# Five row slots for the key table, the identity as a transfer of its own, and x behind context chunk 3

## Chip, cores and metric

The kernel runs on all 8 cores of one Trainium2 chip, one batch element per core, with no exchange between cores. The metric is the device time in microseconds of the slowest core, and the figure for a kernel is the median of its runs.

## What is computed

Per batch element: `x` is 224 x 1024, the context is 750 x 1024. The part of the reference that the change touches:

```python
kv_c = kv @ W_kvc                     # 750 x 256
k_rope = _rope(kv_c @ W_kr, lk)       # 750 x 64
q_c = _layernorm(x) @ W_dq            # 224 x 384
```

Behind it come the queries (`q_c @ W_uq`, `q_c @ W_qr` with a rotation), attention of each query to at most nine keys around its own segment id (`good = (k_ids <= qs) & (k_ids >= qs - LOOKBACK)`), the value and output projections, a residual, a second layer norm, a product with binarized weights and a second residual. Everything is float32; where TensorE works on rounded operands, each is split in a high and a low part.

## The kernel before

The program is written out by hand for the five engines and the DMA queues, with a semaphore for every hand-over; nothing is scheduled by a tool, so the order in the code is the order on each engine. Each engine runs its own list in order, and an instruction that waits holds back all that stands behind it.

**Table stage.** The 750 context rows are cut in 6 chunks of 125. For chunk `c`, TensorE accumulates 8 products of the context chunk with `W_kvc` (L1046) in PSUM bank 6 or 7. ScalarE copies the result twice: whole (L480, `ROW_F`) and rounded (L485, `ROW`); VectorE writes the rounding rest behind it (L772). TensorE turns the whole copy with the identity matrix (`turn_rows`, L1022), ScalarE copies that (L489, `ROW_T`), TensorE makes the key part for rotation from it (`rope_rows`, L1032), VectorE multiplies by cosine and sine (`row_rotate`, L762) and GpSimd adds (L384, `ROPE`). Two stores from ScalarE's queue (`store_rows`, L465 and L466) write the 125 finished rows to `key_table` in DRAM. TensorE's list interleaves the chunks: after product 2 of chunk `c` stands `turn_rows(c - 1)`, after product 6 `rope_rows(c - 1)`, after product 7 `mean_part(c - 1)` (L1011, L1012: column sums of the rows).

`ROW` and `ROPE` have two slots, used in turn. From chunk 2 on L485 and L384 wait until the stores of the chunk before last have landed:

```python
if c >= 2:
    act.wait_ge(row_dma[e], 32 * (c // 2))
    act.wait_ge(S["mean_mm"], c - 1)
act.activation(ROW[0:CK, e, 0:KVC], ...)       # L485
act.wait_ge(S["row_t_mm"], c + 1)
act.activation(ROW_T, ...)                     # L489
```

**Beside it: layer norm of x and the indices.** GpSimd sums x over its eight parts (`x_sums`, L368 to L372); after chunk 3 TensorE takes the mean from that sum (L1057) and spreads the segment ids (L1060); VectorE subtracts the mean in five groups (`norm_center`, L665), builds the window mask (`window_mask`, L727 to L739) and the key indices (`key_index`, L712 to L719); ScalarE squares (L455) and VectorE sums the squares (`norm_sqsum`, L675 to L679).

**dq stage.** TensorE multiplies the centered x by `W_dq`: 3 column blocks `m` of 8 products (L1076). Before block 0 it waits for all five groups of `norm_center` and for `row_rotate(4)` (semaphore `row_rt` at 5), whose PSUM bank the block takes over. Inside block 0 stand `turn_rows(5)` and `rope_rows(5)`. Before block 1 it waits for the indices, for `norm_sqsum` and for `row_rotate(5)`, and multiplies the sum of squares for the variance (L1070). The reciprocal deviation then scales the result on VectorE (L684 to L692, L789), and the queries follow (L1113).

**Queues.** SyncE's queue loads `W_kvc`, context chunks 1 and 2, x, the tables for masks, context chunk 3, constants, chunks 4 and 5, and then all weights in units of 192 or 256 KB through a ring of 8 slots: unit `u` is issued once unit `u - 8` is used (`w_used`, L307). ScalarE's queue loads chunk 0, `W_kr`, then one block of constants (L472: identity, ones, and the cosines and sines of the context rows). L474 rounds the identity and L475 the ones; both stand in ScalarE's list ahead of the first copy of chunk 0. GpSimd gathers table rows by index from the query stage on (L390), once every store and `norm_sqsum` are done.

The functions that the diff touches:

Of the kernel before, what the change touches and what calls it, by code (L numbers as in the profile page):

```python
# [143 lines left out]
def program(nc, x, ctx, seg, segg, kvc, kr, dq, uq, uk, qr, uv, wo, ff, ffn, bias, cst, pre, out):  # L144
# [5 lines left out]
    with es:  # L150
# [63 lines left out]
        ROPE = R4F[:, o:o + 2 * HI].rearrange("p (b n) -> p b n", b=2)  # L214
        ROW = R4[:, o + 2 * HI:o + 2 * TW].rearrange("p (b n) -> p b n", b=2)
        MEAN_ROPE, MEAN = R4F[0:1, o + 2 * TW:o + 2 * TW + HI], R4[0:1, o + 2 * TW + HI:o + 3 * TW]
        RT = R4F[:, o + 3 * TW:o + 3 * TW + 4 * R].rearrange("p (b w n) -> p b w n", b=2, w=2)
        o += 3 * TW + 4 * R
# [76 lines left out]
        def _(sp):  # L295
# [3 lines left out]
            for i in range(FIRST):  # L299
                n = KD // FIRST * KVC  # L300
                sp.dma_start(KVW_F[:, n * i:n * (i + 1)], kvc[:, n * i:n * (i + 1)]).then_inc(kvc_dma[i], 16)
# [41 lines left out]
        def _(pool):  # L343
# [22 lines left out]
            def x_sums():  # L366
                pool.wait_ge(x_dma, 32)
                pool.tensor_tensor(XSUM, X[:, 0:4, :], X[:, 4:8, :], ALU.add).then_inc(S["x_chain"], 1)  # L368
                pool.wait_ge(S["x_chain"], 1)
                pool.tensor_tensor(XSUM[:, 0:2, :], XSUM[:, 0:2, :], XSUM[:, 2:4, :], ALU.add).then_inc(S["x_chain"], 1)  # L370
                pool.wait_ge(S["x_chain"], 2)
                pool.tensor_tensor(XSUM[:, 0, :], XSUM[:, 0, :], XSUM[:, 1, :], ALU.add).then_inc(S["x_sum"], 1)  # L372
# [992 lines left out]
```

## Time and profile before

| | us |
|---|---|
| median of 3 runs | 250.59 |
| the three runs | 250.59, 252.69, 246.87 |
| the profiled execution, own time | 246.75 |
| its span (slowest core, 6) | 244.9 |
| spans of the 8 cores | 236.7 to 244.9 |
| TensorE busy | 204.6 (84%) |
| VectorE busy | 144.2 (59%) |
| ScalarE busy | 111.1 (45%) |
| GpSimd busy | 87.4 (36%) |

The profile is one execution, read on its slowest core; times inside it count from the first instruction of that core. The execution's own time is 1.85 us above the span. The granted clock is TensorE's: 1.00 stands for 2.4 GHz and 0.50 for 1.2 GHz. "PEld" is TensorE's weight load, which overlaps its products; "ACTq" and "SPq" are the instructions that issue transfers. An idle time before an instruction stands in brackets with what ended it; "issue" is a wait for which the profile has no releaser.

### The profile page before, as it was taken

The page shows a single profiled execution, that of the slowest core. Times are in us where ns is not written, and L with a number is a line of the kernel's source. Part 1 is how long each engine was busy: PE and PEld are TensorE (multiplying, and loading weights), DVE is VectorE, ACT ScalarE, POOL GpSimd, SP SyncE. Part 2 cuts the span into 40 slices and gives each one's busy share as a digit, 9 for nine tenths or more (in the row PEclk, how much of TensorE's full clock was granted, in tenths as well). Part 3 has the DMA queues.
Part 4 walks back from the last instruction along what each step waited for, and adds up shares of the span by engine and source line. Part 5 has one row for each costly group of instructions (what it writes and reads, how often), then busy time and mean ns, then how long its engine had stood idle before and what let it go on. Part 6 is the DMA issues. An engine that isn't in the chain of part 4 may idle for free.

```text
span 244.9 us, 3840 instructions; the slowest of 8 cores (236.7 to 244.9 us)
## 1 busy us (share of the span) xinstructions
PE 204.6 (84%) x1312; PEld 188.0 (77%) x1312; DVE 144.2 (59%) x331; ACT 111.1 (45%) x271; POOL 87.4 (36%) x89
## 2 busy tenths in 40 slices
PE   0849649879989988968899997689997889897994
PEld 0638437679989978957898997489996689796993
DVE  0001034456258829663477778935645699996776
ACT  1021021434245635684788887725334454231560
POOL 9706100000265627537993000002424365520313
PEclk9999977979999999999999999958999979999999
DMA  6999721215699997965123252214689999900004
GB/s 145 287 313 311 255 72 33 72 33 169 192 232 270 263 311 223 246 232 159 55 54 123 86 174 86 88 43 130 171 236 308 301 321 300 337 5 0 3 3 150
DMA packets 20473, 41.55 MB, mean 170 GB/s; under 512 B 2440, under 2 KB 8055, under 8 KB 20454
## 3 DMA queue, kind: packets, MB, share of 16 engines
q1 hardware_dynamic: 16746, 33.23, 44.1%
q0 software_dynamic: 1280, 5.24, 8.0%
q10 hardware_dynamic: 2428, 2.83, 4.2%
q8 instruction: 11, 0.18, 0.3%
q14 instruction: 8, 0.07, 0.1%
HBM read 38.46 MB, written 2.84 MB: 169 GB/s over the span
## 4 chain that ended last, share of the span: by engine, by line
PE 42%; DVE 22%; DMA 18%; issue 10%; ACT 4%; POOL 2%; ACTq 1%; POOLq 0%
PE ps L1046 7%; PE ps L1247 5%; DMA consts<-in_cst 5%; DMA w_raw<-in_uk 5%; PE ps L1076 4%; DMA w_raw<-in_wo 4%; PE ps L1113 4%; DMA gathered_split<-key_table,idx 3%; PE ps L990 3%; DVE probs_t L887 3%; PE ps L988 3%; PE ps L989 3%; PE ps L1248 3%; DVE split L893 3%; DVE split L941 2%
## 5 line engine op out<-in xcount | busy, mean ns | idle before, releaser
L355 POOL TENSOR_TENSOR w_low<-w_raw,w_high 128x512 fp32r<-128x512 f32 x32 | 42.8, 1339 | 84.8 <-ACT w_high L444 84.0
L1247 PE MATMUL ps<-heads_split,w_high 128*128 128x448 f32 x128 | 42.9, 389 | 4.4 <-POOL w_low L355 3.6
L1248 PE MATMUL ps<-heads_split,w_low 128*128 128x224 f32 x128 | 34.7, 271 | 0.0
L1046 PE MATMUL ps<-split_f 128*125 128x256 f32 x96 | 27.5, 427 | 7.9 <-DMA split_f<-in_ctx 7.9
L1247 PEld LDWEIGHTS ps<-heads_split,w_high 128*128 128x128 f32 x128 | 24.9, 194 | 8.0 <-POOL w_low L355 4.7
L444 ACT ACTIVATE w_high<-w_raw 128x512 fp32r<-128x512 f32 x24 | 15.1, 630 | 33.7 <-DMA w_raw<-in_wo 23.8
L1113 PE MATMUL ps<-parts,w_raw 128*128 128x224 f32 x144 | 28.6, 353 | 0.0
L1046 PEld LDWEIGHTS ps<-split_f 128*125 128x125 f32 x96 | 18.9, 212 | 11.3 <-DMA split_f<-in_kvc 7.2
L1113 PEld LDWEIGHTS ps<-parts,w_raw 128*128 128x128 f32 x144 | 26.6, 190 | 0.1
L1248 PEld LDWEIGHTS ps<-heads_split,w_low 128*128 128x128 f32 x128 | 25.3, 198 | 0.0
L772 DVE TENSOR_TENSOR parts_split<-ps,parts_split 125x256 fp32r<-125x256 f32 x6 | 2.5, 425 | 32.6 <-ACT parts_split L485 32.6
L384 POOL TENSOR_TENSOR parts<-parts 125x64 f32<-125x64 f32 x12 | 3.6, 321 | 38.7 <-DVE parts L762 38.7
L390 POOL DMA_INDIRECT gathered_split<-key_table,idx x16 | 15.6, 975 | 3.9 <-issue 3.1
L649 DVE TENSOR_TENSOR w_low<-w_raw,w_high 128x512 fp32r<-128x512 f32 x16 | 16.2, 1010 | 0.5
L1285 PE MATMUL ps<-gathered_split,split 128*128 128x224 f32 x128 | 15.1, 277 | 1.2 <-ACT gathered_split L451 1.0
L1285 PEld LDWEIGHTS ps<-gathered_split,split 128*128 128x128 f32 x128 | 14.6, 192 | 1.7 <-issue 1.3
L646 DVE CAST w_high<-w_raw 128x512 fp32r<-128x512 f32 x16 | 10.1, 633 | 9.7 <-DMA w_raw<-in_wo 9.6
L1174 PE MATMUL ps<-split,parts_split 128*128 128x224 f32 x96 | 14.8, 288 | 0.3 <-DVE split L848 0.3
L1076 PE MATMUL ps<-gathered,w_raw 128*128 128x224 f32 x48 | 11.4, 393 | 2.3 <-issue 2.3
L1174 PEld LDWEIGHTS ps<-split,parts_split 128*128 128x128 f32 x96 | 12.1, 192 | 0.6 <-DVE split L848 0.5
L887 DVE TENSOR_TENSOR probs_t<-ps,probs_t 64x112 fp32r<-64x112 f32 x32 | 8.7, 271 | 6.4 <-ACT probs_t L577 6.0
L1076 PEld LDWEIGHTS ps<-gathered,w_raw 128*128 128x128 f32 x48 | 10.0, 214 | 2.8 <-issue 2.6
(163 smaller groups left out, 490.9 us busy)
## 6 DMA issues: line engine op xcount, KB each, us to landing
w_raw<-in_wo SPq DMA_DIRECT2D x32, 256.0 KB
gathered<-in_ffn SPq DMA_DIRECT2D x8, 512.0 KB, 3.5
split_f<-in_ff SPq DMA_DIRECT2D x8, 512.0 KB, 7.6
w_raw<-in_uq SPq DMA_DIRECT2D x16, 192.0 KB
split_f<-in_ctx SPq DMA_DIRECT2D x5, 500.0 KB, 12.1
w_raw<-in_uk SPq DMA_DIRECT2D x8, 256.0 KB
w_raw<-in_uv SPq DMA_DIRECT2D x8, 256.0 KB
w_raw<-in_dq SPq DMA_DIRECT2D x6, 256.0 KB
```

The source lines that it names most:

```text
L355: pool.tensor_tensor(WLO[:, u % NW, 0:WIDTH[u]], WRAW[:, u % NW, 0:WIDTH[u]], WHI[:, u % NW, 0:WIDTH[u]].bitcast(f32), ALU.subtract).then_ ...
L390: pool.indirect_dma_start(out=G[:, t, :].bitcast(f32), out_offset=None, in_=table, in_offset=bass.IndirectOffsetOnAxis(ap=IDX[:, t:t + 1], ...
L444: act.activation(WHI[:, u % NW, 0:WIDTH[u]], WRAW[:, u % NW, 0:WIDTH[u]], ACT.Copy).then_inc(S["w_hi_act"], 1)
L649: dve.tensor_tensor(WLO[:, u % NW, 0:WIDTH[u]], WRAW[:, u % NW, 0:WIDTH[u]], WHI[:, u % NW, 0:WIDTH[u]].bitcast(f32), ALU.subtract).then_i ...
L887: ins = dve.tensor_tensor(PT[half, t % PTR, 1, :, g, :], PS[half, pt_bank(t), 0:ROWS_S].rearrange("p (h q) -> p h q", q=QG), PT[half, t % ...
L1046: last = pe.matmul(PS[0:CK, 6 + e, 0:KVC], CTX[:, c, CK * k:CK * (k + 1)], KVW[:, k, :], start=(k == 0), stop=(k == KD - 1))
L1076: last = pe.matmul(psn(qc_bank[m]), raw_tile(u, t % 4), CEN[:, k, :], start=(k == 0), stop=(k == KD - 1))
L1113: last = pe.matmul(dst, raw_tile(u, k), QCF[:, k, :], start=(k == 0), stop=(k == KC - 1))
L1174: pe.matmul(dst, KT[:, t % KTR, zk, w, :], queries, start=False, stop=False)
L1247: pe.matmul(out_, whi, x2, start=first, stop=False)
L1248: return pe.matmul(out_[:, 0:N], wlo, x2[:, 0:N], start=False, stop=final)
L1285: return pe.matmul(psn(ff_bank[m]), w, Y[:, k, z, :], start=(k == 0 and z == 0), stop=(k == KD - 1 and z == 1))
```

## The change

- `ROPE` and `ROW` get five slots each (`NR = 5`) in a region that is free until the gathers (`GF`, `GR_`, under the gathered rows). L485 and L384 now wait for a store only in chunk 5, for that of chunk 0. There are five `row_dma` semaphores.
- ScalarE's queue loads identity and ones alone, as 128 x 256 elements right behind chunk 0, then `W_kr`, then cosines and sines. L474 and `turn_rows` wait for the first of these only (`ident_dma`).
- SyncE's queue loads context chunk 3 ahead of x.
- `x_sums` moves from GpSimd to VectorE, behind `segments` in chunk 2; `window_mask(0)` moves from chunk 2 to chunk 3, ahead of `norm_center`.
- `row_rotate(5)` moves ahead of `norm_sqsum(0)`.
- The wait for all groups of `norm_center` ahead of dq becomes one wait for each group, at the product that first reads it.
- The waits for `W_kvc` and chunk 0 share a semaphore for each quarter.

```diff
+NR = 5
...
-        ROPE = R4F[:, o:o + 2 * HI].rearrange("p (b n) -> p b n", b=2)
-        ROW = R4[:, o + 2 * HI:o + 2 * TW].rearrange("p (b n) -> p b n", b=2)
+        ROPE = GF[:, 0:NR * HI].rearrange("p (b n) -> p b n", b=NR)
+        ROW = GR_[:, NR * HI:NR * TW].rearrange("p (b n) -> p b n", b=NR)
...
             ctx_load(1)
             ctx_load(2)
+            ctx_load(3)
             for h in range(2):
                 part = slice(HALF_M * N * h, HALF_M * N * (h + 1))
                 sp.dma_start(X[:, :, :].rearrange("p k n -> p (k n)")[:, part], x[:, part]).then_inc(x_dma, 16)
...
-            ctx_load(3)
...
                 pool.wait_ge(S["row_rt"], c + 1)
-                if c >= 2:
-                    pool.wait_ge(row_dma[e], 32 * (c // 2))
+                if c >= NR:
+                    pool.wait_ge(row_dma[c % NR], 32 * (c // NR))
...
-                if c == 0:
-                    x_sums()
...
+            act.dma_start(C[:, 0:C_KCS], cst[:, 0:C_KCS]).then_inc(ident_dma, 16)
             act.dma_start(KR_F[:, :], kr).then_inc(kr_dma, 16)
-            act.dma_start(C[:, 0:C_QC], cst[:, 0:C_QC]).then_inc(table_dma, 16)
-            act.wait_ge(table_dma, 16)
+            act.dma_start(C[:, C_KCS:C_QC], cst[:, C_KCS:C_QC]).then_inc(table_dma, 16)
+            act.wait_ge(ident_dma, 16)
             act.activation(IDENT_R[:, :], IDENT, ACT.Copy).then_inc(S["perm_ready"], 1)
...
-                if c >= 2:
-
-                    act.wait_ge(row_dma[e], 32 * (c // 2))
-                    act.wait_ge(S["mean_mm"], c - 1)
-                act.activation(ROW[0:CK, e, 0:KVC], PS[0:CK, 6 + e, 0:KVC], ACT.Copy).then_inc(S["row_hi"], 1)
+                if c >= NR:
+
+                    act.wait_ge(row_dma[c % NR], 32 * (c // NR))
+                    act.wait_ge(S["mean_mm"], c - NR + 1)
+                act.activation(ROW[0:CK, c % NR, 0:KVC], PS[0:CK, 6 + e, 0:KVC], ACT.Copy).then_inc(S["row_hi"], 1)
...
+            def x_sums():
+                dve.wait_ge(x_dma, 32)
+                dve.tensor_tensor(XSUM, X[:, 0:4, :], X[:, 4:8, :], ALU.add).then_inc(S["x_chain"], 1)
...
                 if c == 2:
                     segments()
+                    x_sums()
+                if c == 3:
                     window_mask(0)
-                if c == 3:
                     for i in range(NG):
                         norm_center(0, i, 2)
                 if c == 4:
                     window_mask(1)
                     key_index()
+            row_rotate(NC - 1)
             norm_sqsum(0)
-            row_rotate(NC - 1)
             norm_rstd(0)
...
-                pe.wait_ge(table_dma, 16)
+                pe.wait_ge(ident_dma, 16)
                 pe.wait_ge(S["row_full"], c + 1)
...
-            pe.wait_ge(S["ln_sub"], NG)
             for m in range(KC):
...
                 for k in range(KD):
+                    if m == 0 and k in [a for a, _ in NORM]:
+                        pe.wait_ge(S["ln_sub"], [a for a, _ in NORM].index(k) + 1)
```

How the lists move, at the places that matter. ScalarE at the start of the program, before (each row is an instruction with the tiles it writes and reads, and the semaphores that it waits for):

```order
L470 DMA split_f<-in_ctx 128x250 x4
L471 DMA kr_sb<-in_kr 128x128
L472 DMA consts<-in_cst 128x640
L474 ACT_TABLE_LOAD
L474 ACTIVATE ident_r<-consts 128x128 [waits table_dma]
L475 ACTIVATE one_r<-consts 128x2
L480 ACTIVATE parts<-ps 125x256 [waits tab_mm]
```

and in the changed kernel, whose line numbers differ by a few:

```order
L462 DMA split_f<-in_ctx 128x250 x4
L463 DMA consts<-in_cst 128x256
L464 DMA kr_sb<-in_kr 128x128
L465 DMA consts<-in_cst 128x384
L467 ACT_TABLE_LOAD
L467 ACTIVATE ident_r<-consts 128x128 [waits ident_dma]
L468 ACTIVATE one_r<-consts 128x2
L473 ACTIVATE parts<-ps 125x256 [waits tab_mm]
```

The constants come in two transfers around `W_kr`, and the first copy of chunk 0 stands behind a wait for the smaller one.

ScalarE from the store of chunk 0 to that of chunk 1, before:

```order
L465 DMA key_table<-parts_split 125x512 [waits row_rope,row_lo]
L466 DMA key_table<-parts 125x128
L480 ACTIVATE parts<-ps 125x256 [waits tab_mm]
L485 ACTIVATE parts_split<-ps 125x256 [waits mean_mm,row_dma0]
L489 ACTIVATE parts<-ps 128x250 [waits rope_mm,row_t_mm]
L465 DMA key_table<-parts_split 125x512 [waits row_rope,row_lo]
```

and now:

```order
L457 DMA key_table<-gathered_split 125x512 [waits row_rope,row_lo]
L458 DMA key_table<-gathered 125x128
L473 ACTIVATE parts<-ps 125x256 [waits tab_mm]
L478 ACTIVATE gathered_split<-ps 125x256
L482 ACTIVATE parts<-ps 128x250 [waits rope_mm,row_t_mm]
L457 DMA key_table<-gathered_split 125x512 [waits row_rope,row_lo]
```

The rounded copy of chunk 2 no longer waits for the store of chunk 0.

VectorE from the rest of chunk 5 (`row_lo`) on, before:

```order
L772 TENSOR_TENSOR parts_split<-ps,parts_split 125x256 [waits row_hi]
L675 TENSOR_TENSOR gathered<-gathered 128x896 [waits ln_sq]
L677 TENSOR_TENSOR gathered<-gathered 128x448 [waits ln_sqpart]
L679 TENSOR_TENSOR tmp<-gathered 128x224 [waits ln_sqpart]
L762 TENSOR_TENSOR parts<-ps,consts 125x64 [waits table_dma,row_rope,rope_mm]
L762 TENSOR_TENSOR parts<-ps,consts 125x64
```

and now:

```order
L773 TENSOR_TENSOR gathered_split<-ps,gathered_split 125x256 [waits row_hi]
L763 TENSOR_TENSOR parts<-ps,consts 125x64 [waits table_dma,row_rope,rope_mm]
L763 TENSOR_TENSOR parts<-ps,consts 125x64
L668 TENSOR_TENSOR gathered<-gathered 128x896 [waits ln_sq]
L670 TENSOR_TENSOR gathered<-gathered 128x448 [waits ln_sqpart]
L672 TENSOR_TENSOR tmp<-gathered 128x224 [waits ln_sqpart]
```

The three additions of the sum of squares now stand behind the two rotations of chunk 5, which wait for `rope_rows(5)` on TensorE.

## Rows read from the trace of the kernel before

**Rows 1.** The cores: span and mean granted TensorE clock.

```profile
core 6: 244.9 us, clock 0.958
```

**Rows 2.** Waits, 0 to 75 us: who waited for whom; total us, times, longest.

```profile
ACT parts_split L485 <- DMA key_table<-parts: 14.0, 4, 8.4
...
PE ps L1032 <- issue: 6.1, 1, 6.1
```

**Rows 3.** Timeline, 0 to 50 us: start, duration, engine, line, operation [idle <- releaser].

```profile
3.89 1.16 ACTq L472 DMA_DIRECT2D consts<-in_cst  x1
...
13.54 1.56 PE L1046 MATMUL ps<-split_f 128*125 128x256 f32 x6 [1.06 <-DMA split_f<-in_ctx]
...
16.57 0.31 ACT L474 ACTIVATE ident_r<-consts 128x128 fp32r<-128x128 f32 x1 [10.20 <-DMA consts<-in_cst]
...
17.39 0.41 PE L1022 MATMUL ps<-consts,parts 125*128 125x125 f32 x2 [2.29 <-ACT parts L480]
...
20.94 2.08 POOL L368 TENSOR_TENSOR gathered<-x_sb 128x896 f32<-128x896 f32 x1
21.12 0.42 DVE L772 TENSOR_TENSOR parts_split<-ps,parts_split 125x256 fp32r<-125x256 f32 x1 [0.82 <-ACT parts_split L485]
...
21.76 0.38 PE L1022 MATMUL ps<-consts,parts 125*128 125x125 f32 x2
...
22.79 0.51 ACTq L466 DMA_DIRECT2D key_table<-parts  x1
...
33.51 0.38 ACT L485 ACTIVATE parts_split<-ps 125x256 fp32r<-125x256 f32 x1 [8.36 <-DMA key_table<-parts]
...
36.52 0.95 PE L1057 MATMUL ps<-gathered,consts 128*128 128x224 f32 x2
...
44.88 0.38 PE L1022 MATMUL ps<-consts,parts 125*128 125x125 f32 x2
```

**Rows 4.** DMA issues: tile, queue, count, KB each, median us from issue to landing.

```profile
kr_sb<-in_kr ACTq DMA_DIRECT2D x1, 64.0 KB, 11.1
```

**Rows 5.** Core 6 by stretch: us; PE, PEld, DVE, ACT, POOL busy; clock, DMA, GB/s.

```profile
17.30:28.20 10.90, 10.81 (x58) 8.99 (x58) 1.56 (x6) 2.02 (x6) 4.98 (x7) 1.00 0.98 317
28.20:34.20 6.00, 0.01 (x1) 0.00 (x0) 0.27 (x1) 0.65 (x2) 0.00 (x0) 0.95 0.26 97
34.20:40.20 6.00, 5.93 (x17) 4.44 (x18) 3.52 (x16) 1.08 (x3) 0.60 (x2) 0.50 0.19 56
...
50.40:56.20 5.80, 5.77 (x25) 5.15 (x25) 2.79 (x6) 2.05 (x3) 0.73 (x3) 0.71 0.21 48
...
42.00:45.00 3.00, 3.00 (x19) 2.50 (x19) 0.36 (x2) 0.39 (x1) 0.60 (x2) 1.00 0.31 95
...
17.00:50.00 33.00, 24.64 (x118) 19.87 (x118) 10.39 (x41) 7.44 (x18) 6.18 (x11) 0.90 0.48 155
...
66.00:110.00 44.00, 39.35 (x255) 38.24 (x253) 30.15 (x76) 25.39 (x58) 23.38 (x23) 1.00 0.88 252
```

**Rows 6.** Timeline, 46 to 57 us: VectorE, and TensorE ahead of blocks 0 and 1.

```profile
46.16 0.42 DVE L772 TENSOR_TENSOR parts_split<-ps,parts_split 125x256 fp32r<-125x256 f32 x1 [2.75 <-ACT parts_split L485]
...
49.97 0.36 DVE L762 TENSOR_TENSOR parts<-ps,consts 125x64 f32<-125x64 f32 x2
...
50.43 2.38 PE L1076 MATMUL ps<-gathered,w_raw 128*128 128x224 f32 x6 [2.34 <-issue]
...
51.39 1.08 DVE L675 TENSOR_TENSOR gathered<-gathered 128x896 f32<-128x896 f32 x1
...
53.16 0.39 DVE L679 TENSOR_TENSOR tmp<-gathered 128x224 f32<-128x224 f32 x1
...
55.63 0.36 DVE L762 TENSOR_TENSOR parts<-ps,consts 125x64 f32<-125x64 f32 x2 [2.08 <-PE ps L1032]
...
56.13 0.62 PE L1070 MATMUL ps<-tmp,consts 128*128 128x224 f32 x2
```

**Rows 7.** The chain that ended last, in the query stage: start, us, what.

```profile
82.06 7.79 DMA w_raw<-in_uk
```

More of the change, by code:

```diff
@@ L213, in program @@
         RSP = R4[:, o + NOPE_N:o + NOPE_N + RSP_N].rearrange("p (b s n) -> p b s n", b=2, s=2)
[L214 to L218 removed]
+        ROPE = GF[:, 0:NR * HI].rearrange("p (b n) -> p b n", b=NR)
+        ROW = GR_[:, NR * HI:NR * TW].rearrange("p (b n) -> p b n", b=NR)
+        assert NR * TW <= 2 * KD * N
+        MEAN_ROPE, MEAN = R4F[0:1, o:o + HI], R4[0:1, o + HI:o + TW]
+        RT = R4F[:, o + TW:o + TW + 4 * R].rearrange("p (b w n) -> p b w n", b=2, w=2)
+        o += TW + 4 * R
         ROW_F, ROW_T = R4F[:, o:o + KVC], R4F[:, o + KVC:o + KVC + KV * CK].rearrange("p (k n) -> p k n", k=KV)
@@ L251, in program @@
         mean_dma = sem("mean_dma")
-        kvc_dma, first_dma = ([sem(f"{name}{i}") for i in range(FIRST)] for name in ("kvc_dma", "first_dma"))
+        first_dma = [sem(f"first_dma{i}") for i in range(FIRST)]
         ctx_dma = [sem(f"ctx_dma{i}") for i in range(NC)]
-        kr_dma, table_dma = sem("kr_dma"), sem("table_dma")
+        kr_dma, table_dma, ident_dma = sem("kr_dma"), sem("table_dma"), sem("ident_dma")
         w_dma = [sem(f"w_dma{i}") for i in range(NW)]
         g_dma = [sem(f"g_dma{i}") for i in range(NT)]
-        row_dma = [sem(f"row_dma{i}") for i in range(2)]
+        row_dma = [sem(f"row_dma{i}") for i in range(NR)]
         ff_dma = [sem(f"ff_dma{i}") for i in range(FF_LOADS)]
@@ L300, in _ @@
                 n = KD // FIRST * KVC
[L301 removed]
+                sp.dma_start(KVW_F[:, n * i:n * (i + 1)], kvc[:, n * i:n * (i + 1)]).then_inc(first_dma[i], 16)
             def unit(u):
@@ L363, in _ @@
             pool.memset(PT[:, :, :, :, :, :].rearrange("p b s h g q -> p (b s h g q)").bitcast(f32), 0.0).then_inc(S["pt_clear"], 1)
[L366 to L372, printed above, removed]
             for c in range(NC):
@@ L382, in _ @@
                                     for w, v in ((0, h), (1, 1 - h)))
-                    both = ROPE[0:CK, e, :].rearrange("p (a n) -> p a n", a=2)[:, :, HALF * h:HALF * (h + 1)]
+                    both = ROPE[0:CK, c % NR, :].rearrange("p (a n) -> p a n", a=2)[:, :, HALF * h:HALF * (h + 1)]
                     ins = pool.tensor_tensor(both, x_cos, x_sin, op)
                 ins.then_inc(S["row_rope"], 1)
-                if c == 0:
-                    x_sums()
             def gather(t):
@@ L395, in _ @@
                 if p == 1:
-                    for e in range(2):
-                        pool.wait_ge(row_dma[e], 32 * (NC // 2))
+                    for i in range(NR):
+                        pool.wait_ge(row_dma[i], 32 * (1 + (NC - 1 - i) // NR))
                     pool.wait_ge(mean_dma, 32)
@@ L464, in store_rows @@
                 act.wait_ge(S["row_rope"], c + 1)
-                act.dma_start(table[CK * c:CK * (c + 1), HI:TW], ROW[0:CK, c % 2, :].bitcast(f32)).then_inc(row_dma[c % 2], 16)
-                act.dma_start(table[CK * c:CK * (c + 1), 0:HI], ROPE[0:CK, c % 2, :]).then_inc(row_dma[c % 2], 16)
+                act.dma_start(table[CK * c:CK * (c + 1), HI:TW], ROW[0:CK, c % NR, :].bitcast(f32)).then_inc(row_dma[c % NR], 16)
+                act.dma_start(table[CK * c:CK * (c + 1), 0:HI], ROPE[0:CK, c % NR, :]).then_inc(row_dma[c % NR], 16)
             for i in range(FIRST):
@@ L505, in _ @@
             act.dma_start(table[MEAN_ROW:MEAN_ROW + 1, 0:HI], MEAN_ROPE).then_inc(mean_dma, 16)
-            for e in range(2):
-                act.wait_ge(row_dma[e], 32 * (NC // 2))
+            for i in range(NR):
+                act.wait_ge(row_dma[i], 32 * (1 + (NC - 1 - i) // NR))
             act.wait_ge(mean_dma, 32)
@@ L751, in window_slot @@
                     dve.tensor_copy(OH[0:QG, :], PRE[0:QG, P_OH:P_OH + GPT * ROWS_S]).then_inc(S["mask_ready"], 1)
+            def x_sums():
+                dve.wait_ge(x_dma, 32)
+                dve.tensor_tensor(XSUM, X[:, 0:4, :], X[:, 4:8, :], ALU.add).then_inc(S["x_chain"], 1)
+                dve.wait_ge(S["x_chain"], 1)
+                dve.tensor_tensor(XSUM[:, 0:2, :], XSUM[:, 0:2, :], XSUM[:, 2:4, :], ALU.add).then_inc(S["x_chain"], 1)
+                dve.wait_ge(S["x_chain"], 2)
+                dve.tensor_tensor(XSUM[:, 0, :], XSUM[:, 0, :], XSUM[:, 1, :], ALU.add).then_inc(S["x_sum"], 1)
             def row_rotate(c):
@@ L1010, in mean_part @@
                 pe.wait_ge(S["perm_ready"], 2)
-                pe.matmul(PS[0:1, 1, 0:KVC], ONE_R[0:CK, 0:1], ROW[0:CK, c % 2, 0:KVC], start=(c == 0), stop=False)
-                pe.matmul(PS[0:1, 1, 0:KVC], ONE_R[0:CK, 0:1], ROW[0:CK, c % 2, KVC:2 * KVC], start=False,
+                pe.matmul(PS[0:1, 1, 0:KVC], ONE_R[0:CK, 0:1], ROW[0:CK, c % NR, 0:KVC], start=(c == 0), stop=False)
+                pe.matmul(PS[0:1, 1, 0:KVC], ONE_R[0:CK, 0:1], ROW[0:CK, c % NR, KVC:2 * KVC], start=False,
                           stop=(c == NC - 1)).then_inc(S["mean_mm"], 1)
             def turn_rows(c):
-                pe.wait_ge(table_dma, 16)
+                pe.wait_ge(ident_dma, 16)
                 pe.wait_ge(S["row_full"], c + 1)
```

5 lines of the change are left out of this document (2 added, 3 removed).

## The prediction

> **What bounds the kernel now.** I read the cores first: core 6 ends last, at 244.9 us [rows 1]; the execution took 246.75 us, 1.85 us more than that span. Then the waits of the first 75 us. TensorE lists one wait of 6.1 us ahead of L1032, `rope_rows(2)`, and ScalarE lists 14.0 us in four waits ahead of L485 for table stores to land [rows 2]. They are one story: L485 of chunk 2 needs slot 0, whose stores were issued by 23.3 us (22.79 plus 0.51), and it starts at 33.51 [rows 3]; L489 stands behind it on ScalarE, and L1032 reads what L489 writes.
>
> The timeline then gives the pace. `turn_rows(0)` starts at 17.39 and `turn_rows(1)` at 21.76 [rows 3], so an undisturbed chunk takes 4.37 us, all of it TensorE work (10.81 busy of 10.90 us, [rows 5]). `turn_rows(4)` should follow 17.5 us after the first, but starts 27.5 us after it, at 44.88 [rows 3]. The stretches say where the rest is: TensorE does nothing from 28.2 to 34.2 us, then works for 6.0 us at a granted clock of 0.50, the 1.2 GHz level, and later runs block 0 of dq at 0.71 after an idle 2.34 us [rows 5, 6]. So the table stage is bound by TensorE, plus a wait for a buffer, plus what the clock takes back after a wait. The path to the end goes through the start of block 1 of dq, at 56.13 [rows 6]; from there on the weight ring is fed by TensorE's own progress, and I treat the rest as moved as a whole.
>
> **The start.** `turn_rows(0)` waits for L480, which stands behind L474, which waits for 640 columns of constants issued at 3.89; L474 starts at 16.57, and `turn_rows(0)` 0.82 us later [rows 3]. The identity now takes the place of `W_kr` in the queue, about 1.2 us earlier (one issue is 1.16, [rows 3]), at 2.7, with 256 of the 640 columns. If it takes as long to land as the constants did (12.7 us from 3.89 to 16.57), it is there at 15.4 and `turn_rows(0)` starts at 16.2; if as long as `W_kr` in that very place, 11.1 us [rows 4], at 13.8 and 14.6. TensorE is busy with products 0 to 2 of chunk 1 until 15.1 (13.54 plus 1.56, [rows 3]), so 15.1 is the floor. I take 15.1, by the row for the same place in the queue: a gain of 2.3 us, with 1.2 at the other end. `W_kr` and the cosines land later than before by the extra issue, and are first needed 2.0 and 2.6 us after `turn_rows(0)`; the constants as a whole were there by 16.57, so they fit with little to spare.
>
> **The slots.** With five slots nothing waits for a store before chunk 5. The removed idle time is 6.0 us and with it goes the half clock behind it: 6.0 us of work at 0.50 is 3.0 us at full level. What is next on TensorE's way is its own work: four chunks of 4.37 us to `turn_rows(4)`, and the products for mean and ids between, 0.95 us at half level for the first [rows 3], 0.75 us for both at full level by my estimate. So `turn_rows(4)` starts 18.2 us after `turn_rows(0)`. From there to where TensorE stands before dq took 3.2 us (44.88 to 50.43 less 2.34), that is 21.4. But dq waits for `row_rotate(4)`, and VectorE has the mask and index chain between: from the rest of chunk 4 at 46.16 to the end of that rotation, 49.97 plus 0.36, is 4.2 us [rows 6]. In the undisturbed chunk 1 that rest (L772, 21.12) starts 0.64 us before `turn_rows(1)` (21.76) [rows 3]; in chunk 4 it came 1.3 us after. So it is now at 17.6, the rotation ends at 21.8, and dq starts 21.9 us after `turn_rows(0)`, with a wait of 0.5 us in place of 2.34. Before it was 33.0 us (17.39 to 50.43). Gain 11.1 us, which agrees with the pieces: 6.0 idle, 3.0 half clock, 1.8 of the wait. dq starts at 37.0.
>
> **x, its sums, the mask.** The sums on VectorE cost what the additions of the same shapes cost, L675 to L679: 51.39 to 53.55, 2.2 us [rows 6]. VectorE was busy 10.39 of 33 us in this stage [rows 5]; 12.6 in 22 us still fits. They stand ahead of `row_rotate(2)`, and x must have landed: GpSimd read it at 20.94 [rows 3]; 500 KB now go first, at 317 GB/s [rows 5] 1.6 us, so 22.5 at the latest, and VectorE comes to the sums at about 15.1 plus 9 us, 24. The price is nothing, with up to 1.5 us if x is as late again. The mask part in chunk 3 also lies under TensorE's chunk. The wait for each group costs nothing and brings nothing, since all groups are centered some 5 us before dq. GpSimd is idle there.
>
> **The swap.** `norm_sqsum` (2.15 us) ran under block 0, at 51.39; `row_rotate(5)` waits for TensorE and ran at 55.63, just ahead of block 1 at 56.13 [rows 6]. Now the sums start only when the rotation is done, and block 1 waits for them: a new idle time of 2.15 us on TensorE. I charge it in full. Block 0 took 5.8 us at 0.71 [rows 5]; at full level that is 4.1. So block 1 starts at 37.0 + 4.1 + 2.15 = 43.25, against 56.13: 12.9 us earlier. The idle 2.15 us resembles the 2.34 us after which the clock fell and cost 1.7 us here; it may cost 0 to 1.7, and I take 0.8. Gain: 12.1 us, bounds 10 and 15 (the last if the swap were free).
>
> **The stores, and a rule against it.** While stores run alone (42 to 45 us) the DMA share is 0.31 of 16 engines [rows 5], and the same share is seen in the tail after 28.2 us (0.26 over 6 us), when all loads but those of these engines are done. So all stores use about five engines. In the Trainium skill, "DMA: Bandwidth & Descriptors", section "Why a DMA increments its semaphore by 16 and not by 1", says a transfer is split over the largest number of engines up to 16 that divides its partitions; for 125 that is 5, and the trace agrees with 0.31. Its section "Queues, rings and completion order" says each engine takes turns between the queues, and that stores in flight need not finish in order; by that the stores, now issued without waiting, would take turns with the weights. It gives the first rival below.
>
> Now stores 0 to 3 are issued at about 20, 25, 29 and 34 us, the first three into a full queue. On these five engines store 0 stretched the full queue's end by 5.0 us (0.26 over 6.0 us, at 0.31). Three of them add 15 us, to 43 us for the last weight loaded ahead, if they take turns; the first dq units, far ahead in that queue, are needed at 37, the last at 46. Cover enough, and I charge nothing.
>
> **Rivals.**
> Slot 0 late: if the stores in flight share their engines evenly, store 0 lands with the others, at 28.2 + 4 x 4.1 = 44.6 (a store of 312 KB takes 3.3 us at the 95 GB/s of 42 to 45 us and 5.0 us by the tail, [rows 5]; 4.1 is between). L485 of chunk 5 needs it at 36.5, and behind it L489 and `rope_rows(5)`, due at 40.2, slip to 45.5: 5.3 us, and 2.2 more for the clock after such a wait. Gain 4.6. For it: five engines only. Against it: store 0 is on its way 4 us before store 1.
> The start stays: if the identity lands where the constants landed, the first term goes. Gain 9.8. For it: the queue is full (0.98). Against it: `W_kr` landed in 11.1 us from there.
> Given back later: from 66 to 110 us the DMA share is 0.88 at 252 GB/s, gathers and weights together [rows 5], and one load of `uk` took 7.8 us on the chain [rows 7]. If some load elsewhere meets the gathers in the same way and half of such a wait is not hidden, by estimate 4 us, the gain is 8.1. Against it: every load there is released by TensorE's progress, so the pattern moves as one.
> Slower: the clock. The place is TensorE's work from the wait for the identity to the queries. Each microsecond of work at 0.50 costs 0.5 us. If the waits of 0.5 to 2 us that remain keep it at 1.2 GHz over all this stage, its 26 us of work take 52, 26 - 12 = 14 us slower than before: 263. It turns slower beyond 24 us of work at half level; the longest such stretch here is 6 us [rows 5].
>
> **How the numbers follow.** On its own execution the forecast gives 246.75 - 12.1 = 234.6. That execution is at the low end: the three runs are 250.59, 252.69 and 246.87, and the mean of all four is 249.2. I predict the time of runs, 249.2 - 12.1 = 237.1. Chances: forecast 0.66; slot 0 late 0.10 (244.6); start stays 0.08 (239.4); given back 0.12 (241.1); slower 0.04 (263). The range runs from the profiled execution with 15 us gained, 231.7, to 243.0, which leaves out the slower case, most of slot 0 late and some spread. A change of 2% is about what a measurement of this kernel can tell from none. Slot 0 late gives 1.9%, so it counts within 2% for the most part: faster 0.87, within 2% 0.09, slower 0.04.
>
> **What would show it.** Right: `turn_rows(0)` near 15.1; no wait of L485 (L478 now) for a store; a clock of 1.00 through chunks 1 to 5; dq near 37.0; an idle 2 us ahead of block 1, ended by VectorE's sums; block 1 near 43.3; the queries 12 us earlier. Wrong: a wait of ScalarE for a store in chunk 5, a wait of TensorE for context or dq units, VectorE waiting for x, or a block 1 that starts right behind block 0 (the swap free). If block 1 is 13 us earlier and the span is not, the loss lies in the query stage's loads.

## The result, and the profile after

| | before | changed |
|---|---|---|
| median of 4 runs, us | 250.0 (246.87 to 252.69) | 238.61 (236.32 to 251.25) |
| ratio | | 0.958, 95% interval 0.945 to 0.971 |
| profiled execution, own time | 246.75 | 238.0 |
| its span, slowest core | 244.9 (core 6) | 236.2 (core 2) |
| mean span of the 8 cores | 239.8 | 228.2 |

The changed kernel is faster, by 4.2% with an interval that stays clear of 2%. In some runs, that of 251.25 among them, the cores of one die ran at a lower clock than the others all through; they are left out of the ratio and of the medians in the table of the experiments, and so are cores 4 to 7 with the identity alone.

The cores of the changed kernel, span and mean granted clock:

```profile
core 0: 219.5 us, clock 1.000
...
core 2: 236.2 us, clock 0.960
...
core 6: 231.7 us, clock 0.956
...
die 0 (median of its cores): 228.2 us, clock 0.978
die 1 (median of its cores): 229.7 us, clock 0.983
```

Core 6, the slowest before [rows 1], is 13.2 us shorter; core 2, now the slowest, is only 0.7 us shorter than it was (236.9). The spans lie 16.7 us apart, against 8.2 before. So the profile is now read on another core, and the table stage is compared first.

The start of core 2 (timeline: start, duration, engine, line, operation, idle time and what ended it), the lines that answer to [rows 3] and the first of [rows 6]:

```profile
3.43 1.24 ACTq L463 DMA_DIRECT2D consts<-in_cst  x1
...
13.54 0.31 ACT L467 ACTIVATE ident_r<-consts 128x128 fp32r<-128x128 f32 x1 [5.62 <-DMA consts<-in_cst]
...
15.03 0.38 PE L1024 MATMUL ps<-consts,parts 125*128 125x125 f32 x2
...
18.10 0.36 DVE L763 TENSOR_TENSOR parts<-ps,consts 125x64 f32<-125x64 f32 x2 [2.97 <-DMA consts<-in_cst]
...
19.37 0.38 PE L1024 MATMUL ps<-consts,parts 125*128 125x125 f32 x2
...
22.67 0.38 ACT L478 ACTIVATE gathered_split<-ps 125x256 fp32r<-125x256 f32 x1
...
23.97 1.09 DVE L748 TENSOR_TENSOR gathered<-x_sb 128x896 f32<-128x896 f32 x1
...
26.77 0.55 PE L1058 MATMUL ps<-gathered,consts 128*128 128x224 f32 x2
...
33.30 0.38 PE L1024 MATMUL ps<-consts,parts 125*128 125x125 f32 x2
...
36.47 0.36 DVE L763 TENSOR_TENSOR parts<-ps,consts 125x64 f32<-125x64 f32 x2
...
36.60 0.38 ACT L478 ACTIVATE gathered_split<-ps 125x256 fp32r<-125x256 f32 x1
...
36.88 1.40 PE L1078 MATMUL ps<-gathered,w_raw 128*128 128x224 f32 x6 [0.37 <-DVE parts L763]
```

Identity and ones are issued at 3.43 and used at 13.54; `turn_rows(0)` starts at 15.03, not 17.39. It is not the identity that it waits for now: TensorE comes to it straight from products 0 to 2 of chunk 1. `turn_rows(1)` follows 4.34 us later. L478, which was L485, shows no wait for a store in any chunk; that of chunk 2 runs at 22.67, not 33.51, and that of chunk 5, which needs the store of chunk 0, at 36.60 without a wait. `turn_rows(4)` stands at 33.30, 18.3 us behind the first. dq starts at 36.88, 0.37 us after TensorE got there, when `row_rotate(4)` at 36.47 has ended. The sums of x run on VectorE at 23.97 with no wait for x. The one line that waits is the first rotation, at 18.10, for the cosines: that block landed 0.6 us too late, and nothing stood behind it.

Behind block 0 of dq, the answer to the rest of [rows 6]:

```profile
40.44 0.36 DVE L763 TENSOR_TENSOR parts<-ps,consts 125x64 f32<-125x64 f32 x2 [3.01 <-PE ps L1034]
...
40.71 1.08 DVE L668 TENSOR_TENSOR gathered<-gathered 128x896 f32<-128x896 f32 x1
...
42.49 0.39 DVE L672 TENSOR_TENSOR tmp<-gathered 128x224 f32<-128x224 f32 x1
...
42.98 0.84 PE L1070 MATMUL ps<-tmp,consts 128*128 128x224 f32 x2 [1.92 <-DVE tmp L672]
```

The two rotations of chunk 5 end at 40.80, the three additions run one after another to 42.88, and block 1 starts at 42.98 after 1.92 us of idle time that VectorE ended.

Stretches of core 2, with the columns of [rows 5]:

```profile
15.00:28.20 13.20, 13.20 (x74) 11.10 (x73) 5.26 (x20) 3.43 (x10) 1.80 (x6) 1.00 1.00 337
28.20:34.20 6.00, 6.00 (x35) 5.12 (x34) 4.98 (x14) 1.42 (x4) 0.60 (x2) 1.00 0.43 159
...
36.88:42.90 6.02, 4.18 (x24) 3.72 (x24) 2.79 (x6) 1.76 (x3) 2.35 (x4) 1.00 0.45 124
42.90:49.40 6.50, 6.42 (x25) 6.13 (x26) 3.83 (x7) 2.53 (x5) 0.00 (x0) 0.74 0.36 110
...
52.00:96.00 44.00, 41.65 (x270) 40.93 (x269) 31.21 (x79) 26.08 (x59) 23.26 (x23) 1.00 0.83 256
```

From 28.2 to 34.2 us, where core 6 did nothing before, TensorE is busy 6.00 of 6.00 us at full clock. Block 0 takes 4.18 us at 1.00, against 5.8 at 0.71. But the clock is 0.74 from 42.9 to 49.4: the new idle time is followed by a fall to 1.2 GHz, as the old one ahead of dq was. The DMA share from 52 to 96 us, about the stretch that was 66 to 110 before, is 0.83 at 256 GB/s, much as before (0.88 at 252).

### The profile page after: what moved, and what is told of

Its sections match the earlier page's. It is cut to its first block, busy times and chain, and to the rows that moved or that the text cites. A ratio compares the mean times of both kernels' runs of the same rounds, so it can differ in the third digit from the quotient of the medians.

```text
span 236.2 us, 3835 instructions; the slowest of 8 cores (219.5 to 236.2 us)
## 1 busy us (share of the span) xinstructions
PE 202.7 (86%) x1312; PEld 187.2 (79%) x1312; DVE 147.8 (63%) x334; ACT 111.2 (47%) x271; POOL 85.4 (36%) x86
## 4 chain that ended last, share of the span: by engine, by line
PE 49%; DVE 25%; DMA 14%; issue 5%; ACT 5%; POOL 1%; ACTq 0%; POOLq 0%; DVEq 0%
PE ps L1047 9%; PE ps L1115 8%; DMA w_raw<-in_wo 7%; PE ps L1249 6%; PE ps L1078 4%; DMA w_raw<-in_uk 4%; PE ps L990 4%; PE ps L992 3%; PE ps L991 3%; DMA split_f<-in_ctx 3%; DVE probs_t L889 3%; DVE split L895 3%; PE ps L1250 3%; PE ps L1287 2%; DVE split L943 1%
## 5 line engine op out<-in xcount | busy, mean ns | idle before, releaser
L357 POOL TENSOR_TENSOR w_low<-w_raw,w_high 128x512 fp32r<-128x512 f32 x32 | 43.1, 1349 | 84.5 <-ACT w_high L436 83.9
L1249 PE MATMUL ps<-heads_split,w_high 128*128 128x448 f32 x128 | 44.0, 396 | 8.3 <-DVE w_low L642 7.3
L1047 PE MATMUL ps<-split_f 128*125 128x256 f32 x96 | 25.9, 412 | 7.9 <-DMA split_f<-in_ctx 7.9
L436 ACT ACTIVATE w_high<-w_raw 128x512 fp32r<-128x512 f32 x24 | 15.1, 631 | 31.2 <-DMA w_raw<-in_wo 23.4
L1047 PEld LDWEIGHTS ps<-split_f 128*125 128x125 f32 x96 | 18.4, 204 | 10.6 <-DMA split_f<-in_ctx 7.9
L1250 PEld LDWEIGHTS ps<-heads_split,w_low 128*128 128x128 f32 x128 | 25.6, 200 | 0.0
L639 DVE CAST w_high<-w_raw 128x512 fp32r<-128x512 f32 x16 | 13.5, 842 | 9.9 <-DMA w_raw<-in_wo 9.9
L1287 PE MATMUL ps<-gathered_split,split 128*128 128x224 f32 x128 | 15.1, 276 | 1.2 <-ACT gathered_split L443 1.0
L378 POOL TENSOR_TENSOR gathered<-parts 125x64 f32<-125x64 f32 x12 | 4.8, 416 | 27.4 <-DVE parts L763 27.4
L642 DVE TENSOR_TENSOR w_low<-w_raw,w_high 128x512 fp32r<-128x512 f32 x16 | 14.1, 882 | 0.6
L773 DVE TENSOR_TENSOR gathered_split<-ps,gathered_split 125x256 fp32r<-125x256 f32 x6 | 2.5, 424 | 16.8 <-ACT gathered_split L478 16.8
L1078 PE MATMUL ps<-gathered,w_raw 128*128 128x224 f32 x48 | 11.4, 394 | 0.4 <-DVE parts L763 0.4
L990 PE MATMUL ps<-split,w_high 128*128 128x224 f32 x32 | 10.5, 327 | 1.4 <-DVE split L895 1.4
```

What stands on the lines that cost most here:

```text
L357: pool.tensor_tensor(WLO[:, u % NW, 0:WIDTH[u]], WRAW[:, u % NW, 0:WIDTH[u]], WHI[:, u % NW, 0:WIDTH[u]].bitcast(f32), ALU.subtract).then_ ...
L436: act.activation(WHI[:, u % NW, 0:WIDTH[u]], WRAW[:, u % NW, 0:WIDTH[u]], ACT.Copy).then_inc(S["w_hi_act"], 1)
L990: pe.matmul(out_, whi, xhi, start=first, stop=False)
L1047: last = pe.matmul(PS[0:CK, 6 + e, 0:KVC], CTX[:, c, CK * k:CK * (k + 1)], KVW[:, k, :], start=(k == 0), stop=(k == KD - 1))
L1078: last = pe.matmul(psn(qc_bank[m]), raw_tile(u, t % 4), CEN[:, k, :], start=(k == 0), stop=(k == KD - 1))
L1249: pe.matmul(out_, whi, x2, start=first, stop=False)
```

## Where the time went, core by core

The starts of a few products on TensorE, mean of the 8 cores (each from the view of that line on each core), tell the stages apart:

| mean of 8 cores, us | before | changed | difference |
|---|---|---|---|
| `turn_rows(0)` | 17.3 | 15.2 | -2.1 |
| dq block 0 | 50.0 | 37.1 | -12.9 |
| dq block 1 (L1070) | 55.3 | 43.2 | -12.1 |
| queries | 61.8 | 50.5 | -11.3 |
| first scores | 105.9 | 93.8 | -12.1 |
| output projection | 170.0 | 157.9 | -12.1 |
| end | 239.8 | 228.2 | -11.6 |

On the mean core the gain is 12.1 us at block 1, 11.3 at the queries, where the clock behind block 1 has fallen on some cores, and again 12.1 at the first scores and the output projection; 11.6 us of it reach the end. The slowest core shows 8.7, since core 2 loses time late: from the output projection to the second mean it takes 53.2 us, the others 43.1 to 50.7. TensorE's longest waits from 155 to 215 us on core 0 and on core 2:

```profile
PE ps L1249 <- DVE w_low L642: 1.5, 2, 1.2
```

```profile
PE ps L1249 <- DVE w_low L642: 7.3, 3, 4.9
```

and the chain of core 2 has two loads of `W_o` in that stretch:

```profile
166.89 9.82 DMA w_raw<-in_wo
...
181.64 7.20 DMA w_raw<-in_wo
```

L642, by which VectorE makes the low part of a unit of `W_o`, is late there because the unit is. Core 0 runs the same program with 1.5 us of such waits. The other part of the difference is the clock: from 155 to 215 us the mean granted clock is 0.94 on core 2 and 1.00 on core 0, by estimate 0.06 of 60 us, 3.6 us. The 5.8 us of longer waits and the clock together are 9.4 of the 9.9 us by which core 2 is slower than core 0 here (53.2 against 43.3). Before, core 6 had one such load of 10.3 us in its chain. Which core is hit differs from run to run; what makes its loads late was not tried.

## Experiments

The last column has medians of runs; the stages are means of 8 cores as above, from one profiled execution of each kernel. The kernels were run in four groups, each on one chip: the first result; sums first, slots alone, identity alone and three slots; the reruns with slots and identity and the sums on GpSimd; two slots and chunk 3 behind x.

| kernel | `turn_rows(0)` | dq | block 1 | queries | end | us |
|---|---|---|---|---|---|---|
| before | 17.3 | 50.0 | 55.3 | 61.8 | 239.8 | |
| changed | 15.2 | 37.1 | 43.2 | 50.5 | 228.2 | 237.6 |
| changed, again | 14.9 | 36.7 | 42.8 | 50.2 | 227.9 | 234.0 |
| sums first | 15.0 | 36.9 | 40.9 | 47.5 | 225.1 | 233.7 |
| sums first, again | 15.5 | 37.4 | 41.5 | 48.0 | 225.2 | 233.0 |
| slots alone | 17.4 | 40.0 | 44.0 | 50.5 | 227.4 | 232.9 |
| slots and identity | 15.8 | 37.7 | 41.7 | 48.2 | 226.8 | 232.8 |
| three slots | 14.4 | 39.5 | 46.6 | 53.4 | 232.8 | 236.7 |
| two slots | 15.1 | 48.7 | 56.0 | 62.7 | 242.3 | 253.2 |
| sums of x on GpSimd | 14.4 | 36.2 | 42.3 | 50.3 | 228.7 | 234.6 |
| chunk 3 behind x | 15.3 | 37.2 | 43.3 | 50.4 | 229.3 | 235.9 |

The last column rests on one to four runs each and scatters by 2 us. The distances between stages up to the queries repeat much better. The first figure of the column comes from the first chip, and the rerun took 234.0 us where I had expected 238.

**Sums first.** The changed kernel with the swap undone:

```diff
-            row_rotate(NC - 1)
             norm_sqsum(0)
+            row_rotate(NC - 1)
```

> The changed kernel with the additions of the sum of squares ahead of the two rotations of chunk 5 again, all else kept. My theory (the swap costs an idle time on TensorE ahead of block 1): no wait before L1070; block 1 starts right behind block 0, at 41.1 us instead of 42.98 on a core whose turn_rows(0) starts at 15.0; the fall to half clock that 4 of 8 cores showed at 42 to 48 us is gone; the queries start 2 to 3.5 us earlier; ratio to the kernel before about 0.945 to 0.95. Rival (the rotation is needed first, for the store and the gathers behind it): block 1 earlier but the first scores at the same time as in the changed kernel, ratio 0.955 to 0.96.

It was run again beside the changed kernel, so that both share a chip:

> The changed kernel itself, as a base on the same chip. Block 1 (L1070) at 42.5 to 44.6 us by core with 1.9 us of idle ahead of it, half clock behind it on some cores; about 238 us.

> The changed kernel with the sums ahead of the rotations once more, now beside the changed kernel on one chip. Theory: 2 to 4 us less than the changed kernel (block 1 at 41 and no half clock behind it), so 234 to 236; rival (no difference in time, since what block 1 gains is waited for later): within 1 us.

Core 5 of the second run of it, TensorE around block 1:

```profile
37.18 1.40 PE L1078 MATMUL ps<-gathered,w_raw 128*128 128x224 f32 x6 [0.37 <-DVE parts L763]
...
41.09 0.28 PE L1014 MATMUL ps<-gathered_split,one_r 125*1 125x256 f32 x1
41.24 0.62 PE L1070 MATMUL ps<-tmp,consts 128*128 128x224 f32 x2
41.69 6.22 PE L1078 MATMUL ps<-gathered,w_raw 128*128 128x224 f32 x32
```

L1070 starts right behind the column sums of chunk 5, with no idle time, and block 1 with it, 4.06 us after dq; in the changed kernel it is 6.10. The 32 products of blocks 1 and 2 take 6.22 us, against 7.72 on core 2 of the changed kernel. From block 1 to the queries takes 6.5 us on every one of 16 cores in the two runs; in the changed kernel and its rerun it is that on 8 cores and 8.2 on the other 8. So the swap costs 1.9 to 2.0 us of idle time, and 1.7 us more on a core where the clock falls. The rival, that the rotation was needed first, is out: the first scores come at 90.7 and 90.9 instead of 93.8 and 93.4. On the mean core the end comes 3.1 and 2.7 us earlier. The time of the slowest core shows less: side by side the medians are 233.0 us (three runs) against 234.0 (two), which is within the 1 us of the rival on record for the rerun and too close to tell. The mean span of the 8 cores over all runs, but for one of 248.21 us, is 225.5 us (six runs) against 228.4 (seven). So the gain at block 1 is shown, and that about as much of it reaches the end of the mean core; what it is worth in the time of the slowest core is not shown.

**Slots alone.** The kernel before with `NR = 5` in the places of the diff, and the shared semaphores of the first loads.

> The kernel before with five slots alone (and the shared semaphores of the first loads, which free the three that five slots need). Theory: no wait of ScalarE for a store; turn_rows(0) stays at 17.4, dq starts 21.9 us after it, at 39.3, block 1 at 43.5, hardly later than in the changed kernel, since the identity's 2.3 us there are given back by the swap; ratio 0.955 to 0.96. Rival (the slots alone uncover another wait, for context chunk 3 behind x or for the sums of x on GpSimd): dq later than 41, with a wait of L1046 for split_f or of L1057.

It gives nearly all: dq at 40.0 and the end at 227.4, earlier than the changed kernel's. What the identity wins there the swap gives back. Its time, 232.9 us against one run of 247.2 of the kernel before on that chip, is a ratio of 0.942, better than the 0.955 to 0.96 that I expected. On five cores dq starts 21.9 or 22.0 us after `turn_rows(0)`, as expected; on three it is 23.6. Core 0 is one of these (TensorE's timeline, then the clock, DMA share and GB/s by microsecond behind PE busy):

```profile
17.86 0.41 PE L1023 MATMUL ps<-consts,parts 125*128 125x125 f32 x2 [2.93 <-ACT parts L481]
18.10 3.27 PE L1046 MATMUL ps<-split_f 128*125 128x256 f32 x8
```

```profile
18.00:19.00 1.00, 1.00 (x5) 0.73 1.04 334
19.00:20.00 1.00, 1.00 (x4) 0.50 1.17 358
...
22.00:23.00 1.00, 1.00 (x7) 1.00 0.97 363
```

The clock falls to 0.50, and the 8 products that otherwise take 1.89 us take 3.27. The idle time ahead of `turn_rows(0)` was 2.93, 2.65 and 3.17 us on the three cores on which it fell (0, 1 and 7), and 1.5 to 2.6 us on the other five. In the kernel before the same happened on cores 3 and 4, behind 2.98 and 3.07 us, and was largely hidden by the wait for the store that followed. Without the wait for the identity this did not happen on any core of the changed kernel. I had not counted this as part of the identity's worth.

**Identity alone.** The kernel before with only the three transfers and `ident_dma`:

```diff
-            act.dma_start(C[:, 0:C_QC], cst[:, 0:C_QC]).then_inc(table_dma, 16)
-            act.wait_ge(table_dma, 16)
+            act.dma_start(C[:, 0:C_KCS], cst[:, 0:C_KCS]).then_inc(ident_dma, 16)
+            act.dma_start(KR_F[:, :], kr).then_inc(kr_dma, 16)
+            act.dma_start(C[:, C_KCS:C_QC], cst[:, C_KCS:C_QC]).then_inc(table_dma, 16)
+            act.wait_ge(ident_dma, 16)
```

> The kernel before with the identity as a transfer of its own alone. Theory: turn_rows(0) at 15.0 to 16.7, but L485 of chunk 2 still waits for the store of chunk 0; that store is issued 2.3 us earlier into the same full queue. If the queue takes turns it lands some 2 us earlier and block 1 starts at 53.5 to 54.5; if it must wait until the queue is empty it lands at the same 33.5, and nothing is gained: block 1 at 55.5 to 56. Ratio 0.985 to 1.0.

It is read on cores 0 to 3 and has no row in the table. `turn_rows(0)` starts at 14.5 us on their mean, dq at 47.8 and block 1 at 53.1. ScalarE of core 0:

```profile
13.85 0.31 ACT L475 ACTIVATE ident_r<-consts 128x128 fp32r<-128x128 f32 x1 [5.74 <-DMA consts<-in_cst]
...
21.18 0.27 ACTq L466 DMA_DIRECT2D key_table<-parts  x1
...
32.51 0.38 ACT L486 ACTIVATE parts_split<-ps 125x256 fp32r<-125x256 f32 x1 [8.96 <-DMA key_table<-parts]
...
32.94 0.37 ACTq L466 DMA_DIRECT2D key_table<-parts  x1
...
37.40 0.38 ACT L486 ACTIVATE parts_split<-ps 125x256 fp32r<-125x256 f32 x1 [1.69 <-DMA key_table<-parts]
```

The store of chunk 0 is issued by 21.45 and holds L486 of chunk 2 until 32.51; on the same core before it was issued by 23.40 and held it until 33.26. On cores 0 to 3 L486 of chunk 2 starts at 32.5, 30.0, 30.2 and 31.0 us, against 33.3, 31.9, 32.9 and 34.2 before. The store of chunk 1, issued by 33.31 at a DMA share of 0.28, lands by 37.40, after 4.1 us. Against the same four cores before (49.7 and 54.6) dq gains 1.9 us and block 1 1.5. On their mean the store of chunk 0 is issued 3.4 us earlier and lands 2.1 us earlier. So the branch in which nothing is gained is out, and an earlier start is worth something even with two slots; the window of the other (53.5 to 54.5 for block 1) is missed by 0.4. How much of it is the identity's is not shown: `turn_rows(0)` starts at 12.9 to 17.3 us on the 16 cores of the two runs with the sums first, which are one and the same kernel.

**Three slots and two.** The changed kernel with `NR = 3` and `NR = 2`.

> The changed kernel with three slots. L478 of chunk 3 now waits for the store of chunk 0, with the stores of chunks 1 and 2 in flight behind it; it is wanted at 27.0 us. My figure: store 0 lands alone and first, between 27.2 and 33.4, so L478 of chunk 3 starts 0 to 6 us late. Rival (stores in flight share their engines evenly, so that all land together): L478 of chunk 3 starts at 36 us or later, and the same sharing would let the wait of chunk 5 bind with five slots only if store 0 landed after 36.6 there.

ScalarE of core 0 with three slots, L478 of chunks 2 to 5:

```profile
22.81 0.38 ACT L478 ACTIVATE gathered_split<-ps 125x256 fp32r<-125x256 f32 x1
...
30.85 0.38 ACT L478 ACTIVATE gathered_split<-ps 125x256 fp32r<-125x256 f32 x1 [3.60 <-DMA key_table<-gathered]
...
34.28 0.38 ACT L478 ACTIVATE gathered_split<-ps 125x256 fp32r<-125x256 f32 x1 [1.15 <-DMA key_table<-gathered]
...
38.97 0.38 ACT L478 ACTIVATE gathered_split<-ps 125x256 fp32r<-125x256 f32 x1
```

Wanted at 27.25 (30.85 less the 3.60 of its wait), L478 of chunk 3 starts at 30.85, when store 0 has landed; that of chunk 4, which needs store 1, at 34.28. The cores 3, 5 and 6 give 31.9, 30.8 and 31.6 for store 0, and 36.4, 35.1 and 35.2 for store 1. The two stores land one after the other, 3.4 to 4.5 us apart on these cores, and not together. The expected window for store 0 (27.2 to 33.4) holds it, and the 36 us of the rival do not. The test is a little weaker than its text says: store 2 is issued only at 31.00 on core 0, behind the L478 that waits, so that store 1 alone was in flight beside store 0. Five slots are more than needed if store 0 lands as here, since chunk 5 comes to L478 at 36.6 in the changed kernel; four were not run.

> The changed kernel with two slots, all else of the change kept. Theory (the slots are nearly the whole gain): L478 of chunk 2 waits again for the store of chunk 0, to about 31 or 32 us as with the identity alone; half clock behind it; dq 33 us after turn_rows(0), at 48; block 1 another 6.1 to 7.8 us later at 54 to 56 for the swap; 249 to 253 us, hardly below the kernel before. Rival (the other parts shorten the stage by themselves): block 1 at 50 or earlier.

```profile
31.27 0.38 ACT L478 ACTIVATE gathered_split<-ps 125x256 fp32r<-125x256 f32 x1 [7.98 <-DMA key_table<-gathered]
```

With two slots L478 of chunk 2 waits 7.98 us on core 0, and dq starts 32.1 to 34.3 us after `turn_rows(0)`, as in the kernel before. Block 1 follows 6.1 to 7.8 us later instead of 4.0 to 5.7. The one run took 253.2 us, and the one run of the kernel before on that chip 244.65, so that this version is slower than the kernel before and not hardly faster. Without the slots the rest of the change is worth 1.3 us at dq (48.7 against 50.0), less than its earlier start of 2.2, and nothing at block 1 (56.0 against 55.3). These stages account for 1 us of the difference; where the rest of it lies was not followed.

**Slots and identity.** The kernel before with these two parts alone.

> The kernel before with the slots and the identity alone: context chunk 3 stays behind x, the sums of x stay on GpSimd, the mask part in chunk 2, the sum of squares ahead of the rotations, one wait for all centered groups. Theory: the other parts of the change bring nothing, so this runs as the changed kernel with the sums first: turn_rows(0) at 15.0 to 16.7, dq 21.9 us later, block 1 at 41, 234 to 236 us. Rival (x behind chunk 3 and the sums on VectorE are needed once the stage is short): a wait of L1046 for chunk 3 or of L1057 for the sums of x, dq later than 38 on most cores, over 237 us.

dq starts 21.9 to 22.0 us after `turn_rows(0)` on all cores and block 1 4.0 us behind it, with no wait for chunk 3 or for the sums of x. To the queries it differs from "sums first, again" by its start alone (15.8 and 15.5). So chunk 3 ahead of x, the sums on VectorE, the mask part in chunk 3 and the waits for each group bring nothing up to the queries that these runs can tell.

**The sums of x back on GpSimd; chunk 3 back behind x.** Each in the changed kernel.

> The changed kernel with the sums of x on GpSimd again, behind its first rotation, x still behind chunk 3. Theory: no difference: L1058 starts when TensorE comes to it, at 26.8, since GpSimd's three additions of 4 us end at about 23 to 25 if x has landed by 19 to 21. Rival: x lands so late that GpSimd holds up the rotation of chunk 1 or L1058: a wait ahead of L1058 and dq later than 37.5.

GpSimd of core 0:

```profile
20.18 2.08 POOL L370 TENSOR_TENSOR gathered<-x_sb 128x896 f32<-128x896 f32 x1 [1.24 <-DMA x_sb<-in_x]
...
23.55 0.68 POOL L374 TENSOR_TENSOR gathered<-gathered 128x224 f32<-128x224 f32 x1
```

x had landed by 20.18, 1.24 us after GpSimd began to wait for it, and the sums were done ahead of the product that reads them. dq starts 21.8 to 21.9 us after `turn_rows(0)` on all 8 cores. No difference.

```diff
             ctx_load(2)
-            ctx_load(3)
...
             sp.dma_start(SEG_I[0:QG, 1, :], segg).then_inc(pre_dma, 16)
+            ctx_load(3)
```

> The changed kernel with context chunk 3 behind x and the mask tables again, as before. Theory: no difference; chunk 3 is needed at 22.4 us on TensorE and was there by then in the version with slots and identity alone: no wait of L1047 for split_f after chunk 1, dq 21.8 to 21.9 us after turn_rows(0). Rival: a wait of L1047 for chunk 3, and so dq over 22.5 us after turn_rows(0) on several cores.

dq starts 21.8 to 21.9 us after `turn_rows(0)` on all 8 cores here too. No difference.

## Why the prediction was right

By its own steps, on core 2 where it names a time:

- **The start.** Forecast 15.1, with TensorE's own products as the floor and the identity there at 13.8; measured 15.03 and 13.54. The row of `W_kr` for the same place in the queue was the right one to go by, though the close agreement is in part luck: the transfer was issued at 3.43 and not at 2.7, and landed after 10.1 us and not 11.1. Neither matters as long as the floor is TensorE's. The worth was sized too small on cores where the wait had let the clock fall (1.7 us on three of eight with slots alone).
- **The slots.** Forecast 21.9 us from `turn_rows(0)` to dq; measured 21.8 or 21.9 on all 8 cores. The wait of 0.5 us for `row_rotate(4)` was 0.37.
- **x, its sums, the mask.** Forecast at no price; the sums began at 23.5 to 25.6 us by core, 3 us or more after x, which lands at 19.0 to 21.0 by core where GpSimd waits for it (the run with the sums on GpSimd), not at 22.5. Putting them back changed nothing.
- **The cosines.** I wrote that they fit with little to spare. They did not quite: the first rotation waited for them until 18.10. It cost nothing, by the slack behind it.
- **The swap.** Forecast 2.15 us; measured 1.92, and 1.9 to 2.0 by undoing it. Block 1 forecast at 43.25, measured 42.98. The clock behind it was charged with 0.8 us, between 0 and 1.7; it fell on 4 of 8 cores and costs 1.7 there, so 0.85 on the mean and 1.7 on the slowest, where the charge for the time of the slowest core should have stood. This term was sized too small.
- **The stores.** With three slots they land in turn, store 0 at 29.1 to 31.9 us by core; of the changed kernel its trace shows that store 0 was there by 36.60. dq's weights were there too. The prediction draws the even sharing of its first rival from a rule on turns between queues, but all table stores stand in one queue, ScalarE's, so that step was an assumption of its own.
- **The rest of the kernel.** Moved as a whole on the mean core (12.1 us at the output projection, 11.6 at the end). On the profiled execution 8.75 us were gained where I wrote 12.1: the slowest core was another, held up by late loads of `W_o` and a lower clock. That the slowest core moves as the mean core does was taken for granted, and this step failed for the profiled execution. The medians of runs are 11.4 us apart, and 238.61 stands against 237.1.

Of the rivals, "slot 0 late" is refuted by the changed kernel itself, where L478 of chunk 5 starts at 36.60 without a wait and not some 8 us later, "the start stays" by the trace, and "given back later" holds for a single core's loads and not by the mechanism that I named: the chain of core 2 shows a load of `uk` of 5.1 us, less than the 7.79 before [rows 7]. The clock rival needed 24 us of work at half level in this stage; from 15 to 55 us the mean clock was 0.96 at least on every core.

The best version is the changed one with the sums first: its mean core ends 2.7 to 3.1 us ahead of the changed kernel's, while the medians on one chip, 233.0 and 234.0 us, are too close to tell. Slots and identity alone do about as well (232.8 us) with far less.

## What to carry to other kernels

Where a slot is freed by a store into a full queue, count the stores' real landing (here 9 to 11 us from issue, and 4.1 at a DMA share of 0.28), not their size, and give slots until the wait is gone: of seven edits this one carried the gain. When such a stage shrinks, look at each piece of work that had been hidden in a wait of the old stage or under a neighbouring block, and keep it ahead of whatever waits for the bounding engine: a sum moved behind a rotation gave back most of what an earlier start had won. Time a stage by its distance from a landmark on every core, since the time of the slowest of eight cores moves by several microseconds for reasons elsewhere.

## What was not expected of the hardware

- An idle time of 1.9 us on TensorE, ahead of block 1, was followed by a fall to 1.2 GHz on 18 of 32 cores (changed kernel, its rerun, sums of x on GpSimd, chunk 3 behind x), each time for 1.7 us in all. With two and three slots, where the same 1.9 us stands behind a stage with longer waits, it fell on 2 of 16. Without that idle time it fell at this place on none of 32 (sums first twice, slots alone, slots and identity). Ahead of `turn_rows(0)`, 1.1 to 3.2 us of idle time gave 3 falls in 8 (slots alone) and 2 in 8 (kernel before): all five behind 2.65 us or more, none behind 2.58 or less. The 0.37 us ahead of dq gave none. So the length of the idle time alone does not tell; what does was not tried.
- Two cores of one program and one execution, both with 1312 products, ended at 219.5 and 236.2 us. The clock (mean 1.000 and 0.960, by estimate 9 us over this span) and waits for one kind of load (1.5 and 7.3 us) make most of that.
- With three slots, stores of 125 rows, issued 3.5 to 4.4 us apart at a DMA share of 0.93 to 1.00, landed 9 to 11 us after issue and 3.4 to 4.5 us apart from each other; one issued at a share of 0.28 (identity alone, core 0) landed after 4.1.
